# V projection and output projection in 64x64 tiles, with their PSUM banks shared and ScalarE's order changed

### What does this kernel compute?

```python
x = x + attention(group_norm(x))
#   x: windows of 8x8 pixels, 64 channels -> (windows, 64 tokens, 64) + modulator
#   q, k, v = split(x @ w_qkv.T + b_qkv); q *= 16 ** -0.5; 4 heads
#   out = softmax(q @ k.T) @ v, heads joined, @ w_proj.T + b_proj
x = x + irfft2(modes(rfft2(group_norm(x))) * W)     # 32 x 17 modes kept
```

### What does the change do?

V and the output projection were matmuls over the whole 128x128 array with block-diagonal weights; now each half of the partitions does its own window with a 64x64 tile, and a call has 8 matmuls of 64 columns where it had 2 of 128. Their results, with q and k, share two banks, one for each half ab. The bank that V had becomes the place of the transposes of unit 0, which wait only for their own subtraction; those of unit 1 wait as both did. The width transform goes from the q/k banks to the second score bank and stands between transposes and values; the scores after it wait until ScalarE has moved its result. Waits on the semaphore of V's matmuls go: V is taken with q/k. ScalarE's order in a tick is V, exponentials of unit 1, q/k, exponentials of unit 0, width modes, where it was q/k, width modes, exponentials, V. VectorE's residual waits for both moves of the tick. The q/k results and the scores are placed by ab (the half of the channels) where they were placed by odd pair: q/k of one ab lie in one bank, and the scores of one ab in one half of the partitions. The order of the calls on TensorE is otherwise kept. In the diff the old versions of functions that moved are left out; they stand in the kernel above. V's weights `w_v` are 64 columns wide now, and `v_diag` has its axes in another order, both with the same numbers.

```diff
-        qk_banks, score_banks = bank("qk_banks", 2), bank("score_banks", 4)
-        value_bank, v_bank = bank("value_bank"), bank("v_bank")
+        proj_banks, score_banks = bank("proj_banks", 2), bank("score_banks", 4)
+        value_bank, turn_bank = bank("value_bank"), bank("turn_bank")
+        qk_out, v_out, heads_out = (proj_banks[:].rearrange("p (b n) -> p b n", b=2)[:, :, lo:hi]
+                                    for lo, hi in ((0, 2 * P), (2 * P, 3 * P), (3 * P, 4 * P)))
+        v_out = v_out.rearrange("p b (h u m) -> p b h u m", h=2, u=UN)
+        modes_out = score_banks[:, 512 + 2 * P:512 + 3 * P]
...
             def scores(s, t):
                 if not live(s, -1, t):
                     return
                 wait_item(pe, kh_ok, s, -1, NC, t + 1)
+                wait_item(pe, shift_ok, s, -1, 2 * NC, 2 * t)
+                wait_item(pe, probs_ok[1], s, -1, NC, t - 1)
                 wait_item(pe, qk_ok, s, -1, NC, t + 1)
-                wait_item(pe, shift_ok, s, -1, 2 * NC, 2 * t)
-                wait_item(pe, probs_ok, s, -1, NU, UN * (t - 1))
+                if t % 4 == 1 and live(s, -3):
+                    wait_item(pe, y_ok, s, -3, 2, (t + 2) // 4 + 1)
                 for twin in range(UP):
-                    for odd in range(2):
+                    for ab in range(2):
                         for half in range(2):
                             for g in range(2):
                                 rows = slice(64 * half + 32 * g, 64 * half + 32 * g + 32)
-                                to, o = 64 * (half ^ odd), 512 * (2 * half + g) + P * twin
+                                to, o = 64 * ab, 512 * (2 * half + g) + P * twin
                                 last = nc.tensor.matmul(score_banks[to:to + 64, o:o + P],
-                                                        qk_sb[rows, t % 4, odd, 0, twin, :],
-                                                        k_heads[rows, t % 4, odd, twin].rearrange("p h n -> p (h n)"),
+                                                        qk_sb[rows, t % 4, ab, 0, twin, :],
+                                                        k_heads[rows, t % 4, ab, twin].rearrange("p h n -> p (h n)"),
                                                         start=True, stop=True)
                 last.then_inc(score_ps, 1)
...
+            def width_transform(s, half):
+                if not live(s, -3):
+                    return
+                wait_item(pe, fold_ok, s, -3, NG, 2 * half + 2)
+                wait_item(pe, y_ok, s, -3, 2, half)
+                if live(s, -1, 4 * half):
+                    wait_item(pe, shift_ok, s, -1, 2 * NC, 8 * half + 1)
+                else:
+                    pe.wait_ge(shift_ok, 2 * NC * S)
+                for a in range(2):
+                    for eo in range(2):
+                        for r in range(2):
+                            o = 32 * (2 * eo + r)
+                            rows = slice(4 * half + 2 * r, 4 * half + 2 * r + 2)
+                            last = nc.tensor.matmul(modes_out[o:o + 32, :], fwd_w[:, eo, a, :], folded[:, eo, rows, a, :],
+                                                    start=(a == 0), stop=(a == 1))
+                last.then_inc(y_ps, 1)
             def values(s, t):
                 if not live(s, -1, t):
                     return
-                wait_item(pe, probs_ok, s, -1, NU, UN * t + UN)
+                wait_item(pe, heads_ok, s, -1, NC, t)
+                for u in range(UN):
+                    wait_item(pe, probs_ok[u], s, -1, NC, t + 1)
                 wait_item(pe, vd_ok, s, -1, NC, t + 1)
-                wait_item(pe, heads_ok, s, -1, NC, t)
...
+            def turn(s, t, u):
+                if not live(s, -1, t):
+                    return
+                if u == 0:
+                    wait_item(pe, probs_ok[0], s, -1, NC, t)
+                    wait_item(pe, shift_ok, s, -1, 2 * NC, 2 * t + 1)
+                else:
+                    wait_item(pe, shift_ok, s, -1, 2 * NC, 2 * t + (3 if live(s, -1, t + 1) else 2))
+                    wait_item(pe, probs_ok[1], s, -1, NC, t)
+                for twin in range(UP):
+                    for g in range(2):
+                        o = (2 * twin + g) * P
+                        last = nc.tensor.transpose((turn_bank, score_banks)[u][:, o:o + P],
+                                                   shifted[:, t % 2, u, g, twin].rearrange("p h n -> p (h n)"),
+                                                   ident[:])
+                last.then_inc(turn_ps[u], 1)
             def project_out(s, c):
                 off, r = ended(c)
                 if not live(s, off):
                     return
-                wait_item(pe, heads_ok, s, off, NC, NC)
-                wait_item(pe, x1_ok, s, off, PS, r)
                 if live(s, -1, c - 1):
                     wait_item(pe, qk_ok, s, -1, NC, c)
+                    wait_item(pe, vd_ok, s, -1, NC, c)
+                wait_item(pe, x1_ok, s, off, PS, r)
+                wait_item(pe, heads_ok, s, off, NC, NC)
                 for i in range(2):
-                    tok = heads[:, (s + off) % 2, 2 * r + i].rearrange("p w j -> p (w j)")
-                    last = nc.tensor.matmul(qk_banks[:, 512 * i + 3 * P:512 * i + 4 * P], tok, w_out[:], start=True, stop=True)
+                    for half in range(2):
+                        for ab in range(2):
+                            rows = slice(64 * ab, 64 * ab + 64)
+                            tok = heads[rows, (s + off) % 2, 2 * r + i].rearrange("p w j -> p (w j)")[:, 64 * half:64 * half + 64]
+                            last = nc.tensor.matmul(heads_out[64 * half:64 * half + 64, ab, C * i:C * i + C], tok,
+                                                    w_out[rows, C * ab:C * ab + C], start=True, stop=True)
                 last.then_inc(out_ps, 1)
+            def project_v(s, c):
+                if not live(s, -1, c):
+                    return
+                wait_item(pe, qk_ok, s, -1, NC, c)
+                wait_item(pe, vd_ok, s, -1, NC, c)
+                wait_item(pe, xt_sum, s, -1, NG, c // 2 + 1)
+                for pair in range(CH):
+                    to = 64 * (pair % 2)
+                    for ab in range(2):
+                        rows = slice(64 * ab, 64 * ab + 64)
+                        nc.tensor.matmul(v_out[to:to + 64, ab, :, pair // 2], xt[rows, (s - 1) % XT, CH * c + pair, :],
+                                         w_v[rows, :], start=True, stop=True)
+            def project_qk(s, c):
+                if not live(s, -1, c):
+                    return
+                tok = xt[:, (s - 1) % XT, CH * c:CH * (c + 1), :]
+                for i in range(2):
+                    for odd in range(2):
+                        for ab in range(2):
+                            rows, to = slice(64 * ab, 64 * ab + 64), 64 * (ab ^ odd)
+                            last = nc.tensor.matmul(qk_out[to:to + 64, ab, P * i:P * i + P], w_qk[rows, i, 64 * ab:64 * ab + 64],
+                                                    tok[rows, odd::2, :], start=True, stop=True)
+                last.then_inc(qk_ps, 1)
             def tick(s, c):
                 scores(s, c - 2)
-                if c in (3, 7) and live(s, -3):
-                    wait_item(pe, y_ok, s, -3, 2, c // 4 + 1)
                 project_out(s, c)
                 project_v(s, c)
                 project_qk(s, c)
+                turn(s, c - 3, 0)
+                turn(s, c - 3, 1)
                 if c in (2, 6):
                     width_transform(s, c // 4)
-                turn(s, c - 3)
                 values(s, c - 4)
...
-            def exponentials(s, t):
+            def spread_v(s, t):
                 if not live(s, -1, t):
                     return
-                for u in range(UN):
-                    unit = UN * t + u
-                    wait_item(act, turn_ps, s, -1, NU, unit + 1)
-                    wait_item(act, value_ps, s, -1, NC, t - 1)
-                    nc.scalar.activation(probs[:, t % 2, u].rearrange("p w g a n -> p (w g a n)"), score_banks[:, 512 * u:512 * u + 512], ACT.Exp)\
-                        .then_inc(probs_ok, 1)
+                wait_item(act, qk_ps, s, -1, NC, t + 1)
+                wait_item(act, value_ps, s, -1, NC, t - 7)
+                for odd in range(2):
+                    for h in range(2):
+                        src = v_out[64 * odd:64 * odd + 64, :, h].rearrange("p b u (g k) -> p b (u g) k", k=HD)
+                        dst = v_diag[64 * h:64 * h + 64, t % NC, :, odd].rearrange("p b u g h k -> p b (u g) h k")
+                        last = nc.scalar.activation(dst[:, :, :, h, :], src, ACT.Copy)
+                last.then_inc(vd_ok, 1)
+            def move_qk(s, t):
+                if not live(s, -1, t):
+                    return
+                wait_item(act, qk_ps, s, -1, NC, t + 1)
```

(121 more changed lines are left out.)

7 lines of the change are left out of this document (2 added, 5 removed).

### What does the profiler show before the change?

One profiled execution on the slowest core, in us unless ns is written; L12 is line 12 of the kernel. 1 busy time (PEld: TensorE's weight loads), 2 busy tenths in 40 slices (PEclk: granted clock), 3 DMA queues, 4 the chain that ended last, 5 costly groups with the idle time before them and its releaser, 6 DMA issues. The chain is left out here.

```text
span 2893.4 us, 137318 instructions; the slowest of 8 cores (2865.5 to 2893.4 us)
## 1 busy us (share of the span) xinstructions
PE 2742.8 (95%) x57838; PEld 1938.2 (67%) x57838; DVE 2016.1 (70%) x3383; ACT 2068.3 (71%) x5095; POOL 1557.1 (54%) x2058
## 2 busy tenths in 40 slices
PE   8888999999999999999999999999999999997994
PEld 1116777777777777777777777777777777776742
DVE  8995777767677777777777777777777777771263
ACT  5656787778778788888888877888887887871110
POOL 0004666666666666666666666666666666652000
PEclk9998999999999999999999999999999999996555
DMA  9993221121111111111122222222222222215699
GB/s 314 338 313 101 84 89 64 63 63 63 63 63 63 64 54 59 62 57 59 61 78 92 92 88 82 92 93 93 93 93 92 93 92 92 78 51 192 224 324 337
DMA packets 68405, 330.44 MB, mean 114 GB/s; under 512 B 26132, under 2 KB 27028, under 8 KB 31448
## 3 DMA queue, kind: packets, MB, share of 16 engines
q1 hardware_dynamic: 67800, 321.66, 32.5%
HBM read 254.26 MB, written 67.37 MB: 111 GB/s over the span
## 5 line engine op out<-in xcount | busy, mean ns | idle before, releaser
L781 DVE TENSOR_REDUCE peak<-score_banks 128x8 f32<-128x512 f32 x1024 | 702.7, 686 | 601.8 <-PE score_banks L576 601.8
L854 POOL TENSOR_SCALAR k_heads<-qk_sb,b_q,head_mask 128x256 f32<-128x256 f32 x1024 | 557.8, 554 | 607.7 <-ACT qk_sb L730 607.4
L785 DVE TENSOR_TENSOR shifted<-score_banks,peak 128x512 f32<-128x512 f32 x1024 | 708.0, 691 | 35.1
L730 ACT ACTIVATE qk_sb<-qk_banks,b_q 128x512 f32<-128x512 f32 x512 | 354.6, 693 | 415.7 <-PE qk_banks L547 412.9
L592 PE MATMUL score_banks<-ident,shifted 128*128 128x128 f32 x4096 | 560.9, 280 | 11.1 <-issue 6.4
L718 ACT ACTIVATE v_diag<-v_bank 64x128 f32<-64x128 f32 x2048 | 553.2, 270 | 18.0
L692 ACT ACTIVATE probs<-score_banks 128x512 f32<-128x512 f32 x1024 | 552.4, 596 | 12.1 <-PE score_banks L592 11.8
L592 PEld LDWEIGHTS score_banks<-ident,shifted 128*128 128x128 f32 x4096 | 439.1, 140 | 102.1 <-DVE shifted L785 70.3
L880 POOL TENSOR_TENSOR sum_sq<-sum_sq,sq 128x512 f32<-128x512 f32 x256 | 326.2, 1274 | 247.2 <-ACT sq L740 247.2
L889 POOL TENSOR_TENSOR shared<-shared,mod_cur 128x512 f32<-128x512 f32 x256 | 324.9, 1270 | 194.9 <-DVE w_qk L831 194.9
L576 PEld LDWEIGHTS score_banks<-k_heads,qk_sb 32*64 32x64 f32 x16384 | 241.7, 131 | 233.5 <-issue 222.3
(11 more groups left out here) (127 smaller groups left out, 2305.0 us busy)
## 6 DMA issues: line engine op xcount, KB each, us to landing
p_x<-in_x SPq DMA_DIRECT2D x64, 1024.0 KB, 7.6
shared<-in_x_t SPq DMA_DIRECT2D x64, 1024.0 KB, 5.6
xs<-in_x SPq DMA_DIRECT2D x64, 1024.0 KB, 5.6
x<-xs SPq DMA_DIRECT2D x28, 1024.0 KB, 5.6
room<-in_w_mix SPq DMA_DIRECT2D x6, 2176.0 KB, 17.2
shared<-x SPq DMA_DIRECT2D x8, 1024.0 KB, 21.1
early_w<-x SPq DMA_DIRECT2D x8, 1024.0 KB, 17.1
room<-x SPq DMA_DIRECT2D x8, 1024.0 KB, 17.0
```

What stands on the lines that cost most here:

```text
L781: nc.vector.tensor_reduce(peak[:, t % 2, half], rows, axis=AX.X, op=ALU.max).then_inc(peak_ok, 1)
L785: nc.vector.tensor_tensor(shifted[:, t % 2, half].rearrange("p g w h n -> p g (w h) n"), rows, peak[:, t % 2, half].unsqueeze(3).to_broadc ...
L854: last = nc.gpsimd.tensor_scalar(k_heads[:, c % 4, :, :, h, :], qk_sb[:, c % 4, :, 1], b_q[:, 1:2], head_mask[:, h:h + 1], ALU.add, ALU.mult)
```

### How long did it take before?

| | |
|---|---|
| median of 3 runs | 2894.37 us (2887.44 to 2899.38) |
| the profiled execution | 2895.22 us, its slowest core's span 2893.4 us |
| cores | 2865.5 to 2893.4 us, granted clock 0.951 to 0.958 |
| busy over the span | PE 2742.8 us (95%), DVE 2016.1 (70%), ACT 2068.3 (71%), POOL 1557.1 (54%) |
| busy in 1000 to 1600 us (inside pass2) | PE 595.52, DVE 437.36, ACT 485.63, POOL 395.19; granted clock 1.00 |

### Faster or slower?

The kernel now needs 5.5% more time.

The changed kernel takes 3063.47 us (median; 3036.41 to 3084.41). The ratio to the kernel before is 1.0553, 95% interval 1.0472 to 1.0635: 5.5% slower, where 2817 us was forecast.

The account below looks back on a forecast made before the run. TensorE was taken to set the pace, with VectorE's chain as the floor at 4.05 us per tick. Plain-tick gains less width-tick losses gave 0.15 us over 512 ticks, about 77 us: 2817 us, range 2745 to 2890 us.

Parts of the forecast that it names:

- TensorE sets the pace, and output and V get 0.33 us shorter: Mid-program TensorE is busy 595.5 of 600 us; output and V in 64x64 tiles fall from 1.09 to 0.76 us per tick.
- No tick is under 4.05 us, a plain one takes 4.12: VectorE's 3.87 us chain plus about 0.2 us of hand-overs sets the floor; plain ticks fall 0.23 us from 4.35.
- The loop through ScalarE: q/k move behind V spread and one exponential, with residual, output and V waiting: nearly as long as VectorE's chain.
- Width ticks lose 0.1 us at most: In one tick of four, scores wait for width modes that ScalarE moves last: no gain, or 0.1 us lost.
- Sum: 77 us faster: Whole kernel: 0.75 x 0.23 - 0.25 x 0.1 = 0.15 us per tick, times 512 ticks about 77 us.
- The way to slower that was named: Shared banks tie output, V, q/k to two ScalarE moves: plain ticks 4.3 us, width ticks +0.6, 2950 us; slower overall 0.13.

### Why was the prediction wrong?

The step of the prediction that failed is one it left out: it set the cost of the added instructions themselves at nothing. The changed kernel took 5.5% or 160 us more than the kernel before, where 77 us less was forecast, and the main cause is the supply of TensorE's instructions. The change adds 12 matmuls a tick, which are 48 instructions, and 887 wait instructions in all, so TensorE runs about 273 instructions a tick instead of 225 (390 and 343 blocks of 256 in 1800 us, at mean ticks of 4.92 and 4.60 us). They come in blocks of 256, 16 KB each. In the kernel before, a block's transfer started 3.5 us (median) before TensorE came to it; in the changed one 2.2 us before. A transfer of 1.0 us and 1.4 us until the first instruction starts make 2.4 us (in no trace of the seven kernels did TensorE start on a block earlier than 2.14 us after its packet's start), and so TensorE stopped at the edges of blocks, in the middle of groups: 105 to 110 times a core for over 1 us, 194 to 200 us in all, against 17 times and 28 us. The test of it is the changed kernel with the same tiles, banks, waits and orders and 48 instructions a tick fewer in the q/k and value matmuls, at the same streamed columns (k's weights and the V of two of four pairs left out for it): 2898 us, no difference from before (ratio 0.9986, 0.9955 to 1.0016). Its stops were 41 to 48 a core, and its undisturbed plain ticks (those with no stop and no stretch at the lower clock) were 0.1 us shorter too, which is some 40 of the 157 us won.

Point by point:

- *TensorE sets the pace, and output and V get 0.33 us shorter.* The direction was right and the size too small: they take 0.28 + 0.23 us, 0.58 us less than before. The halved columns counted almost fully.
- *No tick is under 4.05 us, a plain one takes 4.12.* Undisturbed plain ticks have a median of 4.24 us and a mean of 4.29; about a quarter of them are under 4.05, down to 3.94. The loop through ScalarE was named but cut short: the residual waits for the q/k move, and the next output waits for the residual, as its place in the banks is single. With output and V put back on the whole array, 0.58 us longer, the plain tick was 4.83 us in the median, so lengthening this loop lengthens the tick. But with half of ScalarE's move of V left out, 0.54 us less in the loop, it was still 4.25 us in the mean (4.14 to 4.18 in the median): below 4.2 us something else holds it, and what it is stays open. Of 0.58 us saved on TensorE 0.11 us arrived.
- *Width ticks lose 0.1 us at most.* They lost 0.32 us (5.37 against 5.05). The scores behind them wait for the move of the width modes, which ScalarE does last. With that move put first, in the kernel with fewer instructions, they took 4.6 us and the kernel 72 us less. This term was mis-sized, and it took back what the plain ticks gained: 0.75 x 0.11 against 0.25 x 0.32 us.
- *Sum: 77 us faster.* With these two terms as measured the sum is no gain and no loss. The 160 us come from what the sum did not have: the cost of the added instructions themselves. The sum counted 16 instructions in place of four only as time on the array; the ticks with stops or a lower clock added 0.37 us to the mean tick, against 0.05 before, and 0.32 x 512 = 164 us.
- *The way to slower that was named*, shared banks that tie TensorE to ScalarE, at 2950 us: the tie is real (with the old matmuls in the new banks and orders the kernel took 3111.5 us, 7.3% over before) but hidden behind the shorter tiles, and it isn't what made this kernel slower than before.

The Trainium skill, "Runtime: NRT & Kernel Launch", section on instruction fetch mechanics, says that instructions come in 16 KiB blocks of 256 and that the cost of crossing a boundary is "mostly hidden". This case's trace agrees on the block (567 packets, 9.29 MB). On the cost it agrees for the kernel before, where all that stops and the lower clock add is 0.05 us a tick, and disagrees for the changed one, where it is 0.37 us. Here the measurement decides.

The stops cost more than their own length where the clock follows: after one of 2.44 us the granted clock was 0.53 over the next 3.5 us. On cores 4 to 7 the lower level covers 350 to 385 us of the changed kernel; on the cores of the one before it is 242 to 287 us. Between 300 and 2500 us it covers 99 us in 27 stretches on core 6, against 14 us in 4 before, and 99 of the 104 such stretches on cores 4 to 7 begin within 2 us of the end of a stop of over 1 us at a block edge. At half the clock these 85 us more cost at most some 43 us (an estimate), so the stops are the larger part. How the 164 us divide exactly was not separated. What makes the transfer of a block start when it does is open too; only its lead was read.

A part of the case stays mixed: 48 added instructions in the old kernel, as halved q/k and row-sum matmuls, cost 4.1%, but a good half of it was the groups' own length (undisturbed plain tick 4.48 instead of 4.35 us), and stops rose only from 17 a core to between 42 and 49.

### What carries over to other kernels?

Where TensorE is near full use, count its instructions per us besides its array time: an fp32 matmul is four (two loads, two matmuls), and smaller tiles multiply them. Here 225 in 4.35 us cost almost nothing, 273 in 4.24 us stopped the engine at every fifth block edge; idle time of TensorE inside a group, put down to "issue" and at places a multiple of 256 instructions apart, is the sign. Pair small tiles with wider moving operands, so that the count stays, and look for the last wait of each kind of tick (here one 0.29 us move worth 72 us) before shortening the busy engine.

### What did the runs show of the hardware?

- 64x64 tiles with 64 streamed columns run at nearly half the time of those with 128: 16 instructions in 0.23 to 0.28 us, against 0.55 to 0.60 us. One matmul of 256 columns costs what two of 128 do (0.54 us for 8 instructions, 0.55 for 16), while 32 instructions of 64 columns took 0.09 us longer than 16 of 128 (0.69 against 0.60 us). Why these 32 took more than twice 0.28 us was not looked into.
- TensorE's instruction blocks are brought late: the packet starts a median of 130 to 185 instructions before the block's edge in every kernel here. The transfer takes 1.0 us, and at a stop another 1.4 us pass before the first instruction of it starts. Those 2.4 us are 124 instructions at the pace of 225 in 4.35 us, and 155 at 273 in 4.24 us (an estimate from these figures): the first fits into the lead, the second often doesn't.
- Stops of over 1 us bring stretches at the lower clock with them: nearly every stretch at 1.2 GHz inside pass2 of the changed kernel (99 of 104 on four cores, 300 to 2500 us) began within 2 us of the end of such a stop. Most stops were not followed by one.
